# Expert-sum steps inside the stage that chooses the experts, a one-tap move in two convolutions, and a shared last sum, in a four-batch two-layer kernel

### Which function is being tuned?

```python
sim = jnp.einsum('bpthn,hkpn->bpthk', q, keys)
scores, idx = lax.top_k(sim, K_PER_HEAD)                      # 8 heads, 8 keys per head
...
sc, pk = lax.top_k(all_scores, K_PER_HEAD)
indices = jnp.take_along_axis(all_indices, pk, axis=-1)       # 64 experts per token
de = down_embed[indices]                                      # 256 numbers each
ue = up_embed[indices]                                        # 512 numbers each
z = jnp.einsum('btd,bthkd->bthk', h, de)
z = act(z * jax.nn.softmax(sc, axis=-1))                      # act = silu
out = jnp.einsum('bthk,bthkd->btd', z, ue)
...
x = _layernorm(x + _L1_ffn_ref(x, ...))
```

### Which lines change?

Sixteen of the 128 steps of a batch leave the three other stages. Eleven (`OLD_STEPS`, the last of the old batch) run in `experts` before the first `choose`, with the layer norm and the store of the old batch behind them; five (`NEW_STEPS`, the first of the new batch) run in the same stage, two after the first `choose` and three after the second, and the first softmax and the first gathers come earlier for that. The mixer's scan then holds four steps fewer per batch, the feed-forward block three, the delta rule nine. On ACT instead of DVE now: the first tap of both convolutions, and the addition of 1 inside the silu of the scan stretches. `last_sum` runs 123 steps, and there the second of the two additions of a step is made by TensorE, with a diagonal of weights that ACT makes, into one PSUM bank per tile, which DVE adds once at the end of a tile. Semaphore chains of the stages are merged into one per engine.

```diff
@@ -59,14 +59,15 @@
 MIX_CONV, MIX_Z, MIX_TOP, MIX_OUT, MIX_NORM = 1, 1, 1, 2, 1
-MIX_GROUPS = (8, 10, 12, 14)
+MIX_GROUPS = (8, 11, 14)
 MIX_SCAN = MIX_CONV * XBC_T // 2 + MIX_Z * 2 * NT
 MIX_STEPS = MIX_SCAN + NT * (MIX_TOP + len(MIX_GROUPS)) + (NT - 1) * (MIX_OUT + MIX_NORM)
 DELTA_CONV, DELTA_Z = 1, 1
-DELTA_LEVEL = [(1, 0)] + [(1, 1)] * (NT - 1)
+DELTA_LEVEL = [[(1, 0)] * (LEVELS - 2)] + [[(1, 1), (1, 0), (1, 0), (1, 0), (1, 1)]] * (NT - 1)
 DELTA_LAST = [0] + [1] * (NT - 1)
-DELTA_LOOP = sum((LEVELS - 2) * sum(k) for k in DELTA_LEVEL) + sum(DELTA_LAST)
-FFN = STEPS - MIX_STEPS - DELTA_CONV * QKV_T // 2 - DELTA_Z * 2 * NT - DELTA_LOOP
+DELTA_LOOP = sum(sum(pair) for levels in DELTA_LEVEL for pair in levels) + sum(DELTA_LAST)
+NEW_STEPS, OLD_STEPS = 5, 11
+FFN = STEPS - NEW_STEPS - MIX_STEPS - DELTA_CONV * QKV_T // 2 - DELTA_Z * 2 * NT - DELTA_LOOP - OLD_STEPS
 FFN_FIRST = 3
 FFN_STEPS = [(FFN - FFN_FIRST) // FF_T + (c < (FFN - FFN_FIRST) % FF_T) for c in range(FF_T)]
...
             m.turns = Banks(m.bank, sem, "bank")
+            m.dve_chain, m.act_chain = Chain(None, sem("dve_chain")), Chain(None, sem("act_chain"))
             mixer(nc, d, b, m, sem, sb, beside)
             feed_forward(nc, d, b, m, sem, sb, before)
             delta_rule(nc, d, b, m, sem, sb, before)
-            experts(nc, d, b, m, sem, sb, before)
+            experts(nc, d, b, m, sem, sb, before, ExpertSum(nc, d, b, out, m, sem, (), 0, NEW_STEPS, "u"))
             rewind(nc, [s for n, s in sems.items() if n not in once and not n.startswith("t_in")])
         batch(0, Rounding(nc, d, m, sem), None)
@@ -194,9 +200,11 @@
         for name in [n for n in sems if n.startswith("q_")]:
             del sems[name]
         with nc.Fori(1, BATCH) as b:
-            before = ExpertSum(nc, d, b - 1, out, m, sem, [*range(MIX_SCAN, MIX_STEPS), *range(STEPS - DELTA_LOOP, STEPS)])
+            end = STEPS - OLD_STEPS
+            scan = [*range(NEW_STEPS + MIX_SCAN, NEW_STEPS + MIX_STEPS), *range(end - DELTA_LOOP, end)]
+            before = ExpertSum(nc, d, b - 1, out, m, sem, scan, NEW_STEPS, STEPS, "t")
             batch(b, before, before)
-        last_sum(nc, ExpertSum(nc, d, BATCH - 1, out, m, sem, range(0)))
+        last_sum(nc, ExpertSum(nc, d, BATCH - 1, out, m, sem, (), NEW_STEPS, STEPS, "t"), m, sem)
 def col(m, name, i):
...
@@ -334,31 +342,24 @@
     return ap.rearrange("p (h n) -> p h n", h=h)
-def conv_tiles(nc, dve, chain, sem, tag, tiles, pre, cv, m, wname, bname, ready, between):
+def conv_tiles(nc, dve, chain, sem, tag, tiles, pre, cv, m, wname, between):
     for c0 in range(0, tiles, 2):
         last = {}
-        for k in range(TAPS):
+        for k in range(1, TAPS):
             for c in (c0, c0 + 1):
                 o, i = cv[:, c % 4, :], pre[:, c % 4, k:k + SEQ]
                 w = col(m, wname, c * TAPS + k)
-                if k == 0:
-                    ready(c)
-                    if c >= 4:
-                        dve.wait_ge(sem(f"{tag}_silu"), c - 3)
-                    if bname:
-                        ins = nc.vector.tensor_scalar(o, i, w, col(m, bname, c), ALU.mult, ALU.add)
-                    else:
-                        ins = nc.vector.tensor_scalar(o, i, w, None, ALU.mult)
+                if k == 1:
+                    dve.wait_ge(sem(f"{tag}_tap"), c + 1)
+                else:
+                    chain.after(last[c])
+                ins = nc.vector.scalar_tensor_tensor(o, i, w, o, ALU.mult, ALU.add)
+                if k < TAPS - 1:
                     last[c] = chain.tick(ins)
                 else:
-                    chain.after(last[c])
-                    ins = nc.vector.scalar_tensor_tensor(o, i, w, o, ALU.mult, ALU.add)
-                    if k < TAPS - 1:
-                        last[c] = chain.tick(ins)
-                    else:
-                        ins.then_inc(sem(f"{tag}_cv"), 1)
+                    ins.then_inc(sem(f"{tag}_cv"), 1)
         between()
...
@@ -587,6 +588,11 @@
                         if c >= 4:
                             act.wait_ge(sem("s_cv"), c - 3)
                         A(pre[:, c % 4, TAPS - 1:], bank[c % 2][:], ACT.Identity, bias=col(m, "b_xbc", c)).then_inc(sem("s_pre"), 1)
+                        act.wait_ge(sem("s_pre"), c + 1)
+                        if c >= 4:
+                            act.wait_ge(sem("s_silu"), c - 3)
+                        A(cv[:, c % 4, :], pre[:, c % 4, 0:SEQ], ACT.Identity, bias=col(m, "cb0", c),
+                          scale=col(m, "cw0", c * TAPS)).then_inc(sem("s_tap"), 1)
                     if c >= 2:
                         act.wait_ge(sem("s_cv"), c - 1)
                         A(xc[:, c - 2, :], cv[:, (c - 2) % 4, :], ACT.Silu).then_inc(sem("s_silu"), 1)
...
@@ -1263,8 +1266,6 @@
                 sp.dma_start(m.slotA[:, 0:VD_T * DM], d["w_o1"]).then_inc(sem("g_o_in"), 16)
                 B.read(sp, ("V", NT - 1, 1))
                 sp.dma_start(m.slotB[:], d["w_up0"]).then_inc(sem("e_up0_in"), 16)
-                if before:
-                    before.store(sp)
                 B.read(sp, ("o", NT - 1, 1))
                 sp.dma_start(m.slotC[:], d["w_up1"]).then_inc(sem("e_up1_in"), 16)
                 B.read(sp, ("out", NT - 1))
...
@@ -1283,6 +1284,10 @@
                         if c >= 4:
                             act.wait_ge(sem("g_cv"), c - 3)
                         B.empties(("qkv", c), nc.scalar.copy(pre[:, c % 4, TAPS - 1:], o[:]))
+                        B.emptied(act, ("qkv", c))
+                        if c >= 4:
+                            act.wait_ge(sem("g_silu"), c - 3)
+                        A(cv[:, c % 4, :], pre[:, c % 4, 0:SEQ], ACT.Copy, scale=col(m, "cw1", c * TAPS)).then_inc(sem("g_tap"), 1)
                     if c >= 2:
                         act.wait_ge(sem("g_cv"), c - 1)
                         A(xc[:, c - 2, :], cv[:, (c - 2) % 4, :], ACT.Silu).then_inc(sem("g_silu"), 1)
@@ -1354,7 +1359,7 @@
                         if t:
                             state(t - 1, 2 * (lv - 1))
                         if before:
-                            before.act(act, DELTA_LEVEL[t][0])
+                            before.act(act, DELTA_LEVEL[t][lv - 1][0])
                         for q in range(2):
                             B.read(act, ("X", t, q, lv))
                             if lv < TOP:
@@ -1372,7 +1377,7 @@
                         if t:
                             state(t - 1, 2 * lv - 1)
                         if before:
-                            before.act(act, DELTA_LEVEL[t][1])
+                            before.act(act, DELTA_LEVEL[t][lv - 1][1])
                     if t:
                         state(t - 1, 2 * TOP)
                     if before:
...
@@ -1382,17 +1387,14 @@
                         B.empties(("XO", t, q), nc.scalar.copy(XT[t % 2][LO, 8 * q:8 * q + 8, HI], o))
                     if t:
                         state(t - 1, 2 * TOP + 1)
-                    if before and t == NT - 1:
-                        before.rstd(act)
                 for piece in range(PIECES):
                     state(NT - 1, piece)
             @block.vector
             def _(dve):
-                chain = Chain(dve, sem("g_dve"))
+                chain = m.dve_chain.on(dve)
                 V = nc.vector
-                conv_tiles(nc, dve, chain, sem, "g", QKV_T, pre, cv, m, "cw1", None, lambda c: B.emptied(dve, ("qkv", c)),
-                           lambda: before and before.dve(dve, DELTA_CONV))
+                conv_tiles(nc, dve, chain, sem, "g", QKV_T, pre, cv, m, "cw1", lambda: before and before.dve(dve, DELTA_CONV))
                 o = B.read(dve, "ba")[:, 0:NT * 2 * NV].rearrange("p (t n) -> p t n", t=NT)
                 chain.step(V.tensor_tensor(va[:], o[:, :, NV:], over(row(m, "dtb1"), NT), ALU.add))
                 B.empties("ba", V.tensor_copy(beta[:], o[:, :, 0:NV]))
...
@@ -1698,6 +1698,8 @@
             def _(sp):
                 sp.dma_start(w_q[:].rearrange("p k n -> p (k n)"), d["w_q"]).then_inc(sem("e_q_in"), 16)
                 sp.dma_start(keys[:].rearrange("p k n -> p (k n)"), d["keys"]).then_inc(sem("e_q_in"), 16)
+                if before:
+                    before.store(sp)
                 B.read(sp, ("up", NT - 1, NU - 1))
                 sp.wait_ge(sem("e_xr"), NT)
                 load_x(sp, d, b + 1, m, sem("w_in"))
...
@@ -1740,25 +1741,45 @@
                                                               B.read(act, ("q", t, n))[:].rearrange("p (k l) -> p k l", k=4)))
                     B.empties(("ht", t), nc.scalar.copy(ht[:, t, :], B.read(act, ("ht", t))[:, 0:DP]))
+                def soften(t):
+                    act.wait_ge(sem("e_shift"), t + 1)
+                    A(pr[:, t], pr[:, t], ACT.Exp).then_inc(sem("e_exp"), 1)
+
                 turned(0)
                 for t in range(NT):
                     for r in range(NU):
+                        if before and t == 0:
```

(183 more changed lines are left out.)

13 lines of the change are left out of this document (4 added, 9 removed).

### What does the profiler show before the change?

How to read it: one execution, slowest core, us unless ns; L and a number is a source line. 1 busy time by engine, 2 the same in 40 slices (tenths; PEclk the granted TensorE clock), 3 DMA queues, 4 the chain that set the end, 5 groups by cost and what they waited for, 6 DMA issues and landing times. The chain is left out here.

```text
span 4748.3 us, 83737 instructions
## 1 busy us (share of the span) xinstructions
PE 3472.9 (73%) x33216; PEld 2452.6 (52%) x33216; DVE 2994.4 (63%) x8142; ACT 1265.7 (27%) x3464; POOL 1531.7 (32%) x1460
## 2 busy tenths in 40 slices
PE   6789889887777787796777877887778777877000
PEld 3444578773433476693443376685443356767000
DVE  4643433257876766546777767636688666745888
ACT  2432322224422322222431322212441232222000
POOL 1111211013453432103446423201446242310776
PEclk9889888788898887798888988788889887878555
DMA  3111000124355332324346323214445432322888
GB/s 132 54 58 71 1 2 2 67 106 146 112 180 182 98 98 75 114 81 144 107 139 227 124 62 100 87 58 143 131 130 189 160 96 75 92 105 98 283 287 266
DMA packets 105887, 555.96 MB, mean 117 GB/s; under 512 B 19600, under 2 KB 19984, under 8 KB 97936
## 3 DMA queue, kind: packets, MB, share of 16 engines
q0 software_dynamic: 81920, 402.72, 27.5%
q1 hardware_dynamic: 20976, 143.08, 8.0%
q10 hardware_dynamic: 2592, 4.72, 0.3%
HBM read 541.54 MB, written 8.91 MB: 116 GB/s over the span
## 5 line engine op out<-in xcount | busy, mean ns | idle before, releaser
L1921 POOL DMA_INDIRECT ring<-experts_dram,idx x1024 | 1073.4, 1048 | 1536.6 <-DVE xr L1984 1188.6
L1984 DVE SCALAR_TENSOR_TENSOR xr<-ring,sum_w,xr 128x512 f32<-128x512 f32 x1024 | 780.7, 762 | 66.1 <-ACT sum_w L1946 57.2
L1956 DVE CUSTOM_DVE_ANT_0 ring<-ring,ht 128x256 f32<-128x256 f32 x1024 | 481.4, 470 | 99.5 <-DMA ring<-experts_dram,idx 93.9
L1179 PE MATMUL bank<-g_work 64*64 64x64 f32 x9728 | 339.4, 227 | 58.9 <-DVE g_work L1518 58.7
L653 ACT ACTIVATE s_pre<-bank,s_ncs 128x128 f32<-128x128 f32 x1024 | 287.8, 373 | 342.1 <-PE bank L506 200.9
L1179 PEld LDWEIGHTS bank<-g_work 64*64 64x64 f32 x9728 | 328.4, 142 | 71.5 <-DVE g_work L1518 69.3
L733 DVE TENSOR_TENSOR s_cv<-s_pre,s_g 128x512 f32<-128x512 f32 x256 | 209.9, 847 | 134.3 <-ACT s_pre L653 133.8
L1316 ACT COPY g_work<-bank 128x512 f32<-128x512 f32 x288 | 154.6, 589 | 467.3 <-PE bank L1179 467.3
L1518 DVE TENSOR_TENSOR g_work<-bank,level 128x512 f32<-128x512 f32 x160 | 103.0, 686 | 221.0 <-PE bank L1179 221.0
L517 PE MATMUL bank<-s_cv,s_xd 128*32 128x128 f32 x2048 | 126.5, 325 | 155.8 <-DVE s_cv L733 155.5
L1179 PE MATMUL bank<-g_work,slotB 64*64 64x64 f32 x5120 | 177.4, 227 | 51.6 <-issue 32.2
(11 more groups left out here) (328 smaller groups left out, 6935.2 us busy)
## 6 DMA issues: line engine op xcount, KB each, us to landing
ring<-experts_dram,idx POOLq DMA_INDIRECT x1024, 4.4
slotA<-w_xbc_dram SPq DMA_DIRECT2D x5, 2560.0 KB, 9.2
slotB<-w_z_dram SPq DMA_DIRECT2D x5, 2048.0 KB, 13.7
slotC<-w_o_dram SPq DMA_DIRECT2D x5, 2048.0 KB, 18.2
slotA<-w_qkv_dram SPq DMA_DIRECT2D x4, 2048.0 KB, 8.8
slotB<-w_qkv_dram SPq DMA_DIRECT2D x4, 2048.0 KB, 14.9
slotC<-w_z_dram SPq DMA_DIRECT2D x4, 2048.0 KB, 8.7
slotA<-w_o_dram SPq DMA_DIRECT2D x4, 2048.0 KB, 9.3
```

The source lines that it names most:

```text
L1179: return T.matmul(o[r, i * 64:(i + 1) * 64], left(r, n, i), right(r, n, i), start=True, stop=True)
L1921: self.nc.gpsimd.indirect_dma_start(out=self.s.rows[:, n % EBUF, i, :], out_offset=None, in_=self.d["experts"], in_offset=bass.IndirectOff ...
L1956: self.nc.vector.tensor_tensor_reduce(out=down, in0=down, in1=self.m.ht[:, t, :], scale=1.0, scalar=0.0, op0=ALU.mult, op1=ALU.add, accum_ ...
L1984: self.nc.vector.scalar_tensor_tensor(x, self.s.rows[:, n % EBUF, i, DP:], self.s.w[:, n % EBUF, i:i + 1], x, ALU.mult, ALU.add).then_inc( ...
```

### What were the times without the change?

| | |
|---|---|
| time, median of 3 runs | 4741.49 us (4738.94 to 4755.95) |
| profiled execution: time, span | 4750.24 us, 4748.3 us |
| granted TensorE clock, mean of the span | 0.827 |
| PE busy | 3472.9 us (73%) |
| DVE busy | 2994.4 us (63%) |
| ACT busy | 1265.7 us (27%) |
| POOL busy | 1531.7 us (32%) |

### What was predicted before the run?

It took POOL's gathers to bound the last sum, and TensorE's waits for DVE to bound gains in the batches' busy stages. Terms 33 + 75 + 33 + 10 - 25 gave 126 us, so about 4620 us, within 4545 to 4690.

### What happened to the run time?

The edit saved 3.2% of the run time.

The changed kernel took 4594.69 us, median of four runs (4581.65 to 4606.73), against 4748.09 us before (now the median of four runs): a ratio of 0.9677, 95% interval 0.9642 to 0.9712, or 153.4 us less by the medians. Its profiled execution is the fastest of the four, 4581.65 us with a span of 4579.9 us; so the spans of the two traces differ by more (168.4 us) than the medians do, and gains read by stage from them are somewhat too large in sum.

A forecast was written before the change was run, and what follows sets the result against it.

The forecast's parts named there:

- the leading cause: Batches: the largest predicted term, sixteen steps leaving the busy stages, 75 us of the 126 us gain.
- The moved steps: Three batches: sixteen steps leave scan, delta rule and feed-forward; 75 us come back, of about 37 us of DVE a batch.
- the bound: Busy stages: TensorE's waits for DVE limit what comes back, 8 us scan, 13 delta rule, 4 feed-forward.
- The feed-forward: Feed-forward stage of a batch: some 4 us come back, bounded by TensorE's waits for DVE.
- The scan: Mixer's scan of a batch: some 8 us come back, bounded by TensorE's waits for DVE.
- The choosing stage: Before the first choice: nearly 38 us of DVE idle holds eleven steps; ACT's waits and table reloads cost 25 us in all.
- The fear: Choosing stage: ACT's waits for steps stall TensorE over 40 us each, giving about 4780 us; slower had chance 0.05.
- The first taps on ScalarE (ACT): Convolutions: 26 first taps a batch, some 0.54 us each, leave DVE; 33 us counted of 56 over four batches.
- The addition of 1: Silu of the scan stretches: moving the addition from DVE to ACT brings 10 us.
- The last sum: Last sum: POOL's gathers set the pace; 18 fewer gathers and 12 us of waits for DVE, 33 us counted.

### Why the total came out near the prediction, and where its terms were off

The main cause is the move of sixteen steps out of busy stages into a stage in which DVE was idle. With first taps, the addition of 1 and the last sum's additions left on DVE, moving the steps took the kernel from 4737.4 to 4630.0 us, 107 us of the 153 (4737.4 us is the frame alone: early softmax, late norm and store, and the last sum's first gathers issued early). With only the steps put back, the changed kernel went from 4594.7 to 4690.3 us, 96 us. About 15 us of either figure are the last sum's, in which five steps fewer run. The prediction was 4620 us, 126 us of gain; measured were 4594.7 us and 153. Direction, range and the leading cause held. Several terms were mis-sized, and that the total came so near is in part luck: the taps and the last sum brought 30 us less than predicted, the steps and the choosing stage over 40 us more.

- **The moved steps, 75 us predicted, 100 to 108 by stage.** The prediction bounded what comes back by TensorE's waits for DVE: 13 us a batch in the delta rule, 4 in the feed-forward, 8 in the scan. With the steps moved alone, these stages got shorter by 24.7, 8.0 and 3.5 us, as means of three batches; with only the steps put back, they got longer by 19.7, 8.6 and 4.9 us. (The spans of either pair of traces differ by 13 to 16 us more than the medians, so these figures are somewhat too large.) In the delta rule the wait was sized about right. TensorE's wait for DVE at the levels, the row of 18.3 us, fell to 3.9 us in every batch, 14.4 us. Its longest wait for DVE in that stage, 23.8 us, which the prediction did not count, stayed. What the bound left out is TensorE's own time: with the steps moved alone its idle time in the stage fell by 16.4 us, and its busy time for the same 5048 matmuls by 8.3 us, from 352.7 to 344.4. How much of these 8.3 us belongs to the steps stays open, as batches of the same code show granted clocks of 0.82 to 0.85 in that stage. Two batches of the two kernels with the same granted clock, 0.85, took 432.3 and 409.4 us, so the clock alone does not make the difference.
- **The feed-forward, 4 us a batch of these, 8 measured.** In the last batch TensorE's wait for DVE fell from 8.1 to 4.3 us, as predicted; its wait for POOL fell too, from 4.9 to 2.2 us.
- **The scan, 8 us a batch for its four steps, 3.5 to 4.9 measured.** DVE lost about 9 us there. With the steps moved alone TensorE's wait for DVE fell by 5.0 us in the mean, and 1.9 us of that went into a longer busy time of TensorE, whose granted clock was 0.81 to 0.82 in that run's scans, against 0.82 to 0.85 with the frame alone.
- **The choosing stage, 25 us of cost predicted in all, about 7 measured.** It went from 107.1 to 109.5 us, as a mean of three batches. The fear was that ACT, waiting for the steps' dots, would hold up TensorE. Ahead of the first choice TensorE was busy for 38.6 of 40.2 us all the same. Eleven steps and the norm of the old batch were done 40 us into the stage, and DVE then waited 0.9 us for the first scores; the first choice began 40.3 us into the stage, against 38.0 us before. DVE's wait for scores in that stage of the last batch fell from 64.1 to 3.3 us, so that hole is now full. The Trainium skill, "Perfetto Trace Analysis", section "Optimization Strategy", says that where the most-contended engine changes over time it may help to interleave the regimes; the trace agrees, with 36.5 us of DVE work taken into a stage bound by TensorE for 2.6 us.
- **The first taps on ScalarE (ACT), 33 us predicted, 10 measured, and not told from nothing** (with the taps back on DVE 4604.8 us, ratio 0.9684 against 0.9677). DVE did lose 0.88 us for a pair of tiles, but ACT runs the taps in program order ahead of the silu of the expert-sum step, and DVE's wait for that silu grew from 0.79 to 1.53 us. A pair took 7.80 us, against 7.85 with only the taps back on DVE.
- **The addition of 1, 10 us predicted, 14 measured** (4608.3 us with it back on DVE; that interval meets the changed kernel's). The scan took 218.0 us with it back, against 212.0 in the changed kernel and 214.9 in a run with the same scan code at a lower granted clock: 3 to 6 us a batch.
- **The last sum, 33 us predicted, 26 measured.** That POOL's gathers set the pace, not DVE, was right. With frame and steps moved and both additions left on DVE, it went from 395.7 to 372.8 us, with 238 gathers in it instead of 256; the frame alone, with eight of them ahead of the stage, gave 387.8 us. One addition on TensorE then brought 3 to 6 us: 369.7 us against 372.8 and 376.1 in two runs with both on DVE. The prediction had the sharing take away POOL's 12 us of waits for DVE. It did not: POOL waited 22.3 us, 18.5 of them for TensorE. What got shorter is the gather.
- **The gather's own time.** With half of DVE's additions gone, a gather of the last sum took 1.038 us instead of 1.092, in two kernels that differ in nothing else. The Trainium skill, "SBUF — State Buffer", section "SBUF: two separate sides", says that while DVE runs an operation in a mode that takes two ports, GpSimd (POOL) is locked out of a port pair that the two share and cannot write the descriptors of its own DMAs. No run here shows whether these additions take that pair, so the cause of the shorter gather stays open.

The frame's 13 to 16 us, the steps' 107 and the three moves' 35 come to 155 to 158 us, against 153 measured; as each is taken on top of the one before, they had to add up. The test is in the moves undone one at a time from the changed kernel: they cost 10, 14 and 13 us, 37 in all against 35 together, and the steps 96 against 107.

### What carries over to other kernels?

When side work runs in program order between a stage's own instructions, do not take the table of waits for the whole price. Here the row of waits that the work caused was read about right (13 us predicted, 14.4 measured), but the delta rule gave back 20 to 25 us, most of the 22 to 26 us that DVE lost, though DVE was busy there for only 70% of the time and TensorE for 80%. The feed-forward gave 8 us for 7, the scan 3.5 to 4.9 us for 9, so no one price holds for all stages. Look for the stretch where that engine idles for long, and fill it: 36.5 us of DVE work cost 2.6 us there. When an operation moves to another engine, look at what that engine has next in its order: the taps went to ScalarE ahead of the operation that DVE waits for, and the wait took most of the gain.

### What did the runs show of the hardware?

In the delta rule of the frame alone the same 5048 matmuls took 355.7 us in the last batch and 346.9 us in the batch before it (432.3 us long, granted clock 0.85 against 0.82): one stage of one program varies by 10 us between its batches, along with TensorE's granted clock. A difference of a few us in a single batch of such a stage says nothing of a change. A matmul of 128x512 in fp32 in the last sum of the changed kernel took 1.073 us at granted clocks of 0.57 to 0.58 over that stretch, near the lower of the two levels (1.2 GHz is 0.50), where TensorE was idle between its matmuls; the same shape took a mean of 0.618 us in the mixer's projection of the same kernel. Over the whole last sum, an indirect gather took a mean of 1.033 to 1.037 us in the four kernels with one addition on TensorE and 1.073 to 1.090 us in the four with both on DVE.
